# Feed-forward blocks on raw transposed rows, with the layer norm moved into the weight and the residual add

### What does this kernel compute?

```python
x = x + attn_a(layernorm(x), ...)          # causal, one head
x = x + ffn(layernorm(x), ...)             # feed-forward block, first use
x = x + attn_b(layernorm(x), ...)          # 16 heads, relative positions
x = x + ffn(layernorm(x), ...)             # same weights, second use
x = x + attention (16 heads) ...; x = x + adapter block ...
x = x + windowed attention ...;   x = x + adapter block ...

def ffn(x, fast_b, w_fc, w_proj, u, v, gate):
    h = bitlinear(x, w_fc) + gate * (x @ v.T @ fast_b.T @ u.T)   # 128 -> 512
    r = maximum(h, 0.0)
    return bitlinear(r * r, w_proj)                              # 512 -> 128

def bitlinear(x, w):
    scale = clip(mean(abs(w), axis=1), 1e-05)
    tern = clip(round(w / scale), -1, 1)
    return x @ (tern * scale).T
```

### Which lines change?

The feed-forward block no longer waits for a normalised input. `turnraw` transposes the rows of `X` as they are. The mean is taken out through the weight: a new matrix `center` (identity less 1/128) multiplies the finished hidden weight once (`prep_c`), and the result is copied to `Wfc`. The factor 1/sqrt(var + eps) is left out of the input; since ReLU and square make it a factor 1/(var + eps) of the block's output, `inverse` computes that, and the residual add of `ffn_out` multiplies by it, in one operation for each tile of 128 rows (before: one addition over both tiles). The low-rank term of the hidden weight now opens the accumulation in PSUM during the first attention, and the ternary part follows. In the first feed-forward block the order is written out: both halves' hidden layers, with the second weight's transposes between them, then both output products; the second norms follow with an offset of one unit between the halves instead of six, and without the `warm` transposes. The first half's norm up to `normalise` stands ahead of the second half's `ffn_out`.

```diff
@@ -89,11 +89,11 @@
 
 
 
-FILLS = {"turnx", "a_v", "a_q", "a_k", "a_out", "proj_q", "proj_k", "proj_v", "weigh", "renorm", "unturn", "outproj",
-         "hidden", "ffn_out", "enc", "dec", "total", "base", "down", "prep_fc", "prep_pr", "prep_u"}
+FILLS = {"turnx", "turnraw", "prep_c", "a_v", "a_q", "a_k", "a_out", "proj_q", "proj_k", "proj_v", "weigh", "renorm", "unturn", "outproj",
+         "hidden", "ffn_out", "enc", "dec", "total", "base", "down", "prep_uv", "prep_pr", "prep_u"}
 
 TILES = [hi - lo for lo, hi in PARTS]
-STEPS_DVE = {"rstd": 1, "newton": 1, "a_out": 1, "renorm": 1, "bias": 1, "total": 1, "select": 1, "mid": 1}
+STEPS_DVE = {"rstd": 1, "newton": 1, "a_out": 1, "renorm": 1, "bias": 1, "total": 1, "select": 1, "mid": 1, "inverse": 2}
 NEWTON, PICKS, RELCLIP, TERN_STEPS = 2, 5, 8, 3
 WARM_FIRST = 12
 
@@ -118,15 +118,15 @@
         if kind in FILLS:
             bank = self.free[self.next % len(self.free)]
             self.next += 1
-            counts = ("filled",) if kind not in ("base", "prep_fc") else ()
+            counts = ("filled",) if kind not in ("base", "prep_uv") else ()
         if kind == "dec":
             counts += ("losses",) * len(args[0])
         if kind == "up":
 
             bank, counts = self.latest[("base",) + args].bank, ("filled",)
-        if kind == "prep_uv":
-
-            bank, counts = self.latest[("prep_fc",)].bank, ("filled",)
+        if kind == "prep_fc":
+
+            bank, counts = self.latest[("prep_uv",)].bank, ("filled",)
         steps = STEPS_DVE.get(kind, 0)
         if kind in ("norm_a", "norm_b"):
             steps = TILES[args[1] if kind == "norm_a" else args[0]]
@@ -141,15 +141,19 @@
         c["dve"] = c.get("dve", 0) + steps
         if kind in ("proj_q", "proj_k"):
             c["split"] = c.get("split", 0) + 1
-        if kind not in ("shift", "up", "prep_uv") and bank is not None:
+        if kind not in ("shift", "up", "prep_fc") and bank is not None:
             self.turns[bank] += 1
         e = Event(kind, args, dict(c), bank, self.turns[bank] if bank is not None else 0, steps, dict(self.latest))
         self.events.append(e)
         self.latest[(kind,) + args] = e
 
     def some(self, events):
+
         for e in events:
-            self.add(*e)
+            if e[0] == "banks":
+                self.free = e[1]
+            else:
+                self.add(*e)
 
 
 def sets(n, each):
@@ -177,7 +181,9 @@
 
 
 def ffn(x, p, made, each):
-    return [*norm(x, p, made)] + [("hidden", outs, p) for outs in sets(FT, each)] + [("ffn_out", x, p)]
+
+    return ([("turnraw", x, p, made), ("norm_a", x, p, made), ("norm_b", p), ("inverse", p)]
+            + [("hidden", outs, x, p) for outs in sets(FT, each)] + [("ffn_out", x, p)])
 
 
 def out(a, src, dst, p):
@@ -366,8 +372,8 @@
     parts = range(NP)
 
 
-    chains = [ffn("xa", p, ("a_out", PARTS[p][1] - 1), 1) + norm("xa", p, ("ffn_out", "xa", p)) + proj(POS, p) for p in parts]
-    first, chains[0] = chains[0][:6], chains[0][6:]
+    ahead = [norm("xa", p, ("ffn_out", "xa", p)) + proj(POS, p) for p in parts]
+    feed = [ffn("xa", p, ("a_out", PARTS[p][1] - 1), 1) for p in parts]
     order.some([("load", p) for p in parts] + [("prep", 0), ("prep", 1), ("warm_first", WARM_FIRST)])
     order.some(stagger(0.5, *[norm("xin", p, None)[:-1] for p in parts]))
     order.some([("constants",)])
@@ -377,18 +383,21 @@
     order.free = ODD_BANKS
 
 
-    beside = {0: [("a_v", 0), ("prep_u",)], 1: [("tern", 0, 1)], 3: [("a_v", 1)], 5: [("tern", 0, 2)], 11: outs[:2], 12: first,
-              13: [("mag", 1), ("prep_fc",), ("prep_uv",), ("tern", 1, 0)], 14: outs[2:3] + [("tern", 1, 1)],
-              15: outs[3:] + [("tern", 1, 2)]}
+    beside = {0: [("a_v", 0), ("prep_u",)], 1: [("tern", 0, 1)], 3: [("a_v", 1)],
+              5: [("tern", 0, 2), ("banks", (MB_BANK,)), ("prep_uv",), ("banks", ODD_BANKS[:-1])],
+              11: outs[:2], 13: outs[2:3] + feed[0][:1] + [("prep_fc",)] + feed[0][1:4],
+              14: outs[3:] + [("mag", 1), ("tern", 1, 0), ("prep_c",)] + feed[1][:1],
+              15: [("tern", 1, 1), ("tern", 1, 2)] + feed[1][1:4]}
     pipeline(order, [("a", i) for i in range(len(A_UNITS))], [((slot + 0.1) / 3, (slot + 0.1) / 3, e) for slot, e in beside.items()])
     order.free = ALL_BANKS
-    order.some([("prep_pr",)])
-
-
-    later = [e for p in parts[1:] for e in chains[p] if e[0] in ("spread_q", "place_q", "q_out")]
-    chains = [[e for e in c if e not in later] for c in chains]
-    chains[0] += [("qh_load", 0)]
-    order.some(kept_warm(stagger(6, *chains)))
+    order.some(feed[0][4:8] + [("prep_pr",)] + feed[1][4:8] + feed[0][8:])
+    order.some([e for e in ahead[0] if e[0] in ("norm_a", "norm_b", "rstd", "newton", "normalise")] + feed[1][8:])
+
+
+    later = [e for p in parts[1:] for e in ahead[p] if e[0] in ("spread_q", "place_q", "q_out")]
+    ahead = [[e for e in c if e not in later] for c in ahead]
+    ahead[0] = ahead[0][6:] + [("qh_load", 0)]
+    order.some(stagger(1, *ahead))
     order.some([("warm", WARM_UNITS[POS])] + [("relclip", n) for n in range(RELCLIP)] + [("qh_mask", 0, 0), ("qh_mask", 0, 1)])
 
 
@@ -446,7 +455,8 @@
         cidx_i = sb("cidx_i", [P, NA], I32)
         cidx_f = sb("cidx_f", [P, NA])
         wrap = sb("wrap", [P, NA])
-        Wfc = sb("Wfc", [P, HID])
+        Wraw, Wfc = sb("Wraw", [P, HID]), sb("Wfc", [P, HID])
+        center = sb("center", [P, P])
         Wpr = sb("Wpr", [P, FT, E])
         relhigh, relmid = sb("relhigh", [P, 2], BF16), sb("relmid", [P, 2], BF16)
         relrest, rellow, relsum0, relsum1 = (sb(n, [P, 2]) for n in ("relrest", "rellow", "relsum0", "relsum1"))
...
@@ -528,6 +539,10 @@
             for ev in events:
                 if ev.kind in handlers:
                     handlers[ev.kind](ev, *ev.args)
+
+        def raw_turned(ev, x_, p):
+
+            return next(e for k, e in ev.earlier.items() if k[:3] == ("turnraw", x_, p))
 
         def M(ev):
 
@@ -737,33 +752,40 @@
                     ins = pe.transpose(dst[:, P * t:P * t + P], src(t), idf)
                 ins.then_inc(filled, 1)
 
-            def made(ev, which):
+            def made(ev, which, begun):
                 _, high_, low_, *_ = latent(which)
                 for t in range(FT):
                     for n, v in enumerate((high_, low_)):
                         v = v.rearrange("p t i -> p (t i)")
-                        ins = pe.matmul(M(ev)[:, P * t:P * t + P], v[:, P * t:P * t + P], idf, start=(t, n) == (0, 0),
+                        ins = pe.matmul(M(ev)[:, P * t:P * t + P], v[:, P * t:P * t + P], idf, start=not begun and (t, n) == (0, 0),
                                         stop=False, skip_group_check=True)
                 return ins
 
             def prep_fc(ev):
-                take(ev)
                 pe.wait_ge(tern_ready[0], 1)
-                made(ev, 0)
+                made(ev, 0, True).then_inc(filled, 1)
 
             def prep_pr(ev):
                 take(ev)
                 pe.wait_ge(tern_ready[1], 1)
-                made(ev, 1).then_inc(filled, 1)
+                made(ev, 1, False).then_inc(filled, 1)
 
             def prep_u(ev):
                 take(ev)
                 pe.wait_ge(w_prep, 16)
                 pe.matmul(M(ev)[0:RANK, :], w("fast_b", RANK), w("uT", RANK), start=True, stop=True).then_inc(filled, 1)
 
+            def prep_c(ev):
+
+                take(ev)
+                pe.wait_ge(idents_ready, 1)
+                pe.wait_ge(*read(ev.last("prep_fc")))
+                pe.matmul(M(ev), center[:, :], Wraw[:, :], start=True, stop=True).then_inc(filled, 1)
+
             def prep_uv(ev):
+                take(ev)
                 pe.wait_ge(*read(ev.last("prep_u")))
-                pe.matmul(M(ev), w("v", RANK), U2[:, :], start=False, stop=True, skip_group_check=True).then_inc(filled, 1)
+                pe.matmul(M(ev), w("v", RANK), U2[:, :], start=True, stop=False, skip_group_check=True)
 
             def scores(ev, a, *args):
                 r, half, last = ev.bank // 2, args[-1], args[-1] == halves_of(a, *args)[-1]
@@ -965,10 +987,16 @@
                 pe.wait_ge(normed, ev.c["normalise"])
                 turned(ev, M(ev), lambda k: xn[:, PARTS[p][0] + k, :], TILES[p])
 
-            def hidden(ev, outs, p):
-                take(ev)
-                pe.wait_ge(*read(ev.last("prep_uv")))
-                pe.wait_ge(*read(ev.last("turnx", p)))
+            def turnraw(ev, x_, p, made):
+
+                take(ev)
+                pe.wait_ge(*read(ev.last(*made)))
+                turned(ev, M(ev), lambda k: X[x_][:, PARTS[p][0] + k, :], TILES[p])
+
+            def hidden(ev, outs, x_, p):
+                take(ev)
+                pe.wait_ge(*read(ev.last("prep_c")))
+                pe.wait_ge(*read(raw_turned(ev, x_, p)))
                 for k, c in enumerate(outs):
```

(36 more changed lines are left out.)

### What does the profiler show before the change?

The page is one execution under the profiler, slowest core; times in us unless marked ns, Lnnn a source line. Parts: engine busy times, 40 slices in busy tenths (PEclk is TensorE's granted clock), DMA queues, the critical chain, the costliest instruction groups (busy, mean ns, idle before and its releaser), DMA issues.

```text
span 400.3 us, 9880 instructions; the slowest of 8 cores (392.7 to 400.3 us)
## 1 busy us (share of the span) xinstructions
PE 322.5 (81%) x4150; PEld 269.8 (67%) x4150; DVE 235.1 (59%) x635; ACT 153.3 (38%) x365; POOL 30.0 (8%) x32
## 2 busy tenths in 40 slices
PE   8887773699999998988854898988785639997865
PEld 6676663689999987875743676776564436775654
DVE  5754354265455456463443888898346628986536
ACT  2422320043343433443211666656562302545660
POOL 7000000068401200000000000000000000000000
PEclk9999899599999999995795999999999587999998
DMA  6810057622204000001102000000000296000000
GB/s 159 243 47 2 19 119 179 159 80 61 49 2 106 3 2 2 2 2 41 39 19 62 2 4 2 2 2 2 2 2 0 73 158 88 2 2 2 2 0 29
DMA packets 19147, 17.68 MB, mean 44 GB/s; under 512 B 1184, under 2 KB 18080, under 8 KB 18464
## 3 DMA queue, kind: packets, MB, share of 16 engines
q1 hardware_dynamic: 19104, 17.05, 18.2%
HBM read 12.59 MB, written 4.46 MB: 43 GB/s over the span
## 4 chain that ended last, share of the span: by engine, by line
PE 61%; ACT 13%; DVE 13%; DMA 7%; issue 5%; SPq 0%; POOL 0%; DVEq 0%; ACTq 0%; POOLq 0%
PE SB L837 9%; PE MB L939 8%; PE SB L859 7%; PE SB L808 6%; ACT PT L1056 5%; PE SB L820 4%; ACT sq L1127 4%; PE TB L724 3%; DMA slots_k<-K 3%; DVE MX L1212 2%; DMA QO<-slots_q 2%; PE MB L729 2%; PE SB L939 2%; PE TB L849 2%; PE SB L812 2%
## 5 line engine op out<-in xcount | busy, mean ns | idle before, releaser
L1056 ACT ACTIVATE PT<-SB 128x512 f32<-128x512 f32 x156 | 84.8, 594 | 111.8 <-PE SB L859 111.6
L1212 DVE TENSOR_REDUCE MX<-SB 128x128 bf16<-128x512 f32 (+3 forms) x122 | 100.1, 824 | 24.3 <-PE SB L808 12.9
L1220 DVE TENSOR_REDUCE NM<-TB 128x2 bf16<-128x256 bf16 (+2 forms) x83 | 38.6, 466 | 34.0 <-PE TB L849 33.7
L859 PE MATMUL SB<-negident_b,NM 128*128 128x256 bf16 (+1 forms) x372 | 49.2, 260 | 3.5 <-DVE NM L1220 3.5
L808 PE MATMUL SB<-QO,KO 128*128 128x128 bf16 x368 | 35.2, 230 | 19.9 <-DMA KO<-slots_k 8.1
L837 PE MATMUL SB<-QH,W 128*128 128x128 f32 x320 | 48.9, 291 | 0.0
L808 PEld LDWEIGHTS SB<-QO,KO 128*128 128x128 bf16 x368 | 23.6, 102 | 32.6 <-issue 19.1
L837 PEld LDWEIGHTS SB<-QH,W 128*128 128x128 f32 x320 | 41.4, 196 | 0.0
L724 PE MATMUL TB<-ident_b 128*128 128x128 bf16 x550 | 37.2, 230 | 2.8 <-ACT rs L1071 2.8
L724 PEld LDWEIGHTS TB<-ident_b 128*128 128x128 bf16 x550 | 35.4, 104 | 4.5 <-ACT rs L1071 3.7
L859 PEld LDWEIGHTS SB<-negident_b,NM 128*128 128x128 bf16 x372 | 31.2, 99 | 10.0 <-DVE NM L1220 5.5
(11 more groups left out here) (194 smaller groups left out, 396.1 us busy)
## 6 DMA issues: line engine op xcount, KB each, us to landing
QH<-q_scratch SPq DMA_DIRECT2D x4, 1024.0 KB, 8.5
W<-packed_dram SPq DMA_DIRECT2D x1, 1874.0 KB, 12.2
PT<-packed_dram SPq DMA_DIRECT2D x1, 968.5 KB, 8.0
W<-packed_dram SPq DMA_DIRECT2D x1, 932.0 KB, 4.9
slots_k<-K SPq DMA_DIRECT2D x4, 192.0 KB, 4.6
slots_q<-Q SPq DMA_DIRECT2D x4, 192.0 KB, 2.9
KP<-slots_k SPq DMA_DIRECT2D x4, 192.0 KB
QP<-slots_q SPq DMA_DIRECT2D x4, 192.0 KB
```

What stands on the lines that cost most here:

```text
L859: ins = pe.matmul(dst, NM[:, r, i:i + 1].broadcast_to([P, P]), negident_b[:, :].unsqueeze(1).broadcast_to([P, reps, P]), start=False, stop ...
L1056: act.activation(probs(a, 2 * it + hg)[:, t, h0:h0 + nh, i0:i0 + ni], slots(a, r)[:, t, :, :], ACT.Exp, scale=8.0 ** -0.5).then_inc(draine ...
L1212: ins = dve.tensor_reduce(dst, src, AX.X, ALU.max)
L1220: dve.tensor_reduce(NM[:, r, 0:q], TB[:, 0:P * q].rearrange("p (q j) -> p q j", q=q), AX.X, ALU.max).then_inc(rowmax_ready, 1)
```

### What were the times without the change?

| what | value |
|---|---|
| median of 3 runs | 400.16 us (399.65 to 402.67) |
| profiled execution: span of the slowest core (core 2) | 400.3 us |
| spans of the eight cores | 392.7 to 400.3 us |
| TensorE, VectorE, ScalarE busy | 81%, 59%, 38% |
| chain that ended last, by engine | PE 61%, ACT 13%, DVE 13%, DMA 7%, issue 5% |
| 26 to 42 us: TensorE busy, granted clock | 10.88 of 16 us, 0.98 |
| 42 to 46 us: TensorE busy, granted clock | 4.00 of 4 us, 0.64 |
| 46 to 53 us: TensorE busy, granted clock | 5.54 of 7 us, 1.00 |
| 61 to 73 us: TensorE busy, granted clock | 2.87 of 12 us, 0.82 |
| 73 to 80 us: TensorE busy, granted clock | 6.67 of 7 us, 0.57 |
| 190 to 200 us: TensorE busy, granted clock | 8.18 of 10 us, 0.75 |

### Faster or slower?

Change in run time: -1.2%.

The kernel took 397.4 us (median, 395.4 to 397.7) and the one before 401.2 us (399.7 to 402.7), with a ratio of 0.9878 (0.9839 to 0.9917). By the ratio that is 1.2% or 4.9 us shorter; the two medians are 3.8 us apart. The forecast was 389.6 us, so 10.6 us shorter.

A forecast was written before the change was run, and what follows sets the result against it. The prediction took TensorE to bound the kernel except in two stretches where a serial chain sets the end: 400.2 - 7.5 - 3.1 = 389.6 us, range 384.5 to 395.0.

The forecast's parts named there:

- The first stretch: Between first and second attention (26 to 73 us): both halves follow at once, last split of K near 52; 7.5 us sooner.
- The second stretch: Tail of the second attention (187 to 205 us): hidden layer starts near 193.1 instead of 196.25; 3.1 us gained.
- The first half of the second block: Its share of the gain from the raw transpose lies under busy TensorE: nothing.
- The way to a slower end: No warm transposes before first stage's norms: half clock through projections and first scores, about 405 us; slower by over 1%: 0.02.

### Why was the prediction wrong?

The change made the kernel 4.9 us shorter (by the ratio of times, 0.9878) where 10.6 were forecast. The main cause of the gain is that the 16-head attention starts 7.6 us sooner (first scores at 66.3 us against 73.9, medians of the cores). The main cause of the shortfall is TensorE's clock at the second feed-forward block: the change took away the warm transposes that ran beside the norm, and from 186 to 194 us the eight cores of the changed kernel had granted clocks of 0.50 to 0.62 (0.50 is 1.2 GHz), where the same products had run at full clock.

**The first stretch, forecast as 7.5 us: the size was right, in part by luck.** The prediction said that both halves follow at once instead of six units apart and that the last half's split of K would end at 52 us, and it took the load of QH that stands ahead on the queue as a reason why only a part of that arrives. The split ended at 52.9 and the first scores moved by 7.6 us. But with the raw rows kept and the six units restored, the first scores start at 64.7 us, sooner than with the change, though the last half's split of K then ends only at 55.6 us. What the first scores follow is when the first half gets through to the load of QH, whose 1 MB stands on the queue ahead of the last half's data. From the issue of QH to the first scores it is 15.8 us before, 16.2 after, and 15.6 to 17.1 in the variants; from the end of the split it is 9.1 to 13.9. No run moved the load by itself. The first half had been held up by 40 warm transposes (3.6 us at a granted clock of 0.64) between its own transpose and its projections. With nothing but that run taken out of the kernel before, QH was issued 3.9 us sooner, the first scores started 3.0 us sooner, and the kernel took 396.8 us, 0.9914 of its time (0.9890 to 0.9939). That is about two thirds of what the whole change gained in time, and about half of the 8.0 us by which the load of QH moved. How the other half divides was not isolated: with normalised rows in the new order the load moved by 6.9 us, with raw rows in the old order by 10.4. The prediction named this run, but only as something that delayed the second half.

The Trainium skill, "DMA: Bandwidth & Descriptors", section on queues, rings and completion order, says that what SyncE issues lies in one row of rings and that each DMA engine takes descriptors in ring order. By that rule a small transfer waits behind a large one that was issued ahead of it; the trace agrees: the spread of K took 8.07 us on the chain behind the QH load that had been issued 3.3 us earlier, where a spread issued ahead of that load had landed in 1.7 us.

**The second stretch, forecast as 3.1 us of gain: the step that failed.** The prediction said that without the norm ahead of it the hidden layer of the last half starts 3.1 us sooner, and took the rest of the block to last as long as before. The hidden layer did start 2.6 us sooner relative to the residual add ahead of it (1.7 us after it instead of 4.3, medians). But the rest of the block lasted 8.5 to 8.6 us on every core, from the hidden layer to the block's residual add, where it had been 5.05, so the gain was given back with about 0.9 us on top: 10.2 us from residual add to residual add, 9.3 before (medians). The 16 instructions of the output product took 3.75 us against 2.02 at full clock. That it is the clock and not the new arithmetic is shown so: in one execution of a kernel whose second block had raw rows only in its last half, two cores took 6.6 us for the block from add to add, at a granted clock of 1.00, and four took 10.3 to 10.4, at 0.51 to 0.53. With short runs of transposes, 51 in all, put into TensorE's waits of that kernel, every core read kept the full clock, took 6.6 us, and the kernel took 390.2 to 390.6 us. With normalised rows in the whole second block, where 40 warm transposes run in the norm's shadow, the products took 2.02 us again on every core and the kernel 395.4 us, about 2 us less than with the change.

The Trainium skill, "TensorE: Matmul & The Clock Gate", Part 1, says that the throttled clock is the default, that activity releases it, and that the array falls to half when it has been idle. The trace agrees in direction: the clock fell where TensorE waited between short products, and stayed up where those waits were filled. The same section calls the number of matmuls that run before the clock rises run-variable. Here cores of one execution differed too: two of them had TensorE busy for the same 3.72 us in the 6 us from 170 to 176 us, though not with the same instructions, and one then fell while the other didn't.

**The first half of the second block, put at nothing: mis-sized.** It lies under busy TensorE for most of its length, but its end meets the end of the attention. From the end of the last scores to the residual add the changed kernel needed 16.3 us (median; 15.7 to 16.4 over the cores), the one before 13.4 (12.9 to 16.1). By the landmarks 2.5 us of the lead were lost there. With that half back on normalised rows three cores needed 13.2 us, all at a granted clock of 1.00, and the rest 14.7 to 15.5, at 0.88 to 0.78. The changed kernel had 0.88 on one core (15.7 us) and 0.79 on the others (16.1 to 16.4 us). So at like clocks its raw rows cost about 1 us there, and the larger part of the loss goes with the clock; this is read across cores, and no run isolates it. On core 1 of the changed kernel the last transpose of the row maxima stands behind the Q projection in TensorE's order, and the last weighing ran at half clock (3.61 us, against 1.94 at full clock before).

**The way to a slower end.** The prediction did see that fewer warm transposes could lower the clock, but looked for it at the projections and first scores of the first stretch. There the clock did fall (0.69 from 37 to 50 us on core 2, before 0.87), and the first scores still came 7.6 us sooner. It was not carried over to the second block, where the same removal stood on the path with nothing behind it to hide in.

**What stays open.** 1.2 us of the lead were lost between the first scores of the third attention (-4.8) and the end (-3.6). No run isolates this; it is within the range by which cores of one execution differ there (183.3 to 185.5 us before).

### What carries over to other kernels?

When a change shortens a wait of TensorE in which filler work ran, price the products behind the wait at both clocks before counting the saving, and fill what waits are left with runs no longer than the wait. A filler run is free only if no real work stands behind it in TensorE's order: look at every chain that is interleaved there, not only the one it was meant for. And where a small transfer on the critical path shares a queue with a large one that is issued ahead of it, look at what holds up the large one: here the end followed its issue.

### What did the runs show of the hardware?

- Cores of one execution, with the same program, can take different clocks. With raw rows only in the last half of the second block, spans were 384.3 to 387.0 us on three cores and 390.2 to 393.9 us on five. Core 0 had a granted clock of 0.72 from 176 to 184 us and 0.50 from 184 to 192, core 6 had 1.00 from 170 to 184. A single core's trace, and above all the slowest core's, may show either.
- The clock came back behind dense work of either kind. On core 2 of the kernel before it was 0.50 from 190 to 195 us, while 40 warm transposes ran, and 0.99 from 195 to 200. On core 1 of the changed kernel it was 0.50 from 186 to 194 us, with the output product of 3.75 us at the end of that stretch, and 1.00 from 196 to 200, behind the transposes that follow the product. In the first case the products came behind the rise, in the second ahead of it.
- The load of QH (1 MB) took 10.0 us to land before and 10.3 after; starting it 8 us sooner hardly changed how long it takes. A spread of 64 KB took 1.7 us ahead of it and 8.1 us behind it on the same queue.
